# Chunk 0 of a state-space decoder: both sums on TensorE, every second B product on VectorE, keys and values inside the schedule

### What is the reference?

```python
# x: (4, 1024, 512) f32, ctx: (4, 64, 512)
h   = x + mamba(rmsnorm(x, norm1))            # 1024 channels, 16 states
h   = h + (silu(xn @ w1.T) * (xn @ w2.T)) @ w3.T
x   = layernorm(x + h)
x   = layernorm(x + cross_attention(x, ctx))  # temperature from the first scores
x   = layernorm(x + lora_ffn(x))              # 8 experts, top 2

# the scan inside mamba
dA  = exp(dt[b,l,d] * A[d,n]);  dBu = dt[b,l,d] * B[b,l,n] * u[b,l,d]
h_t = dA_t * h_(t-1) + dBu_t
y   = sum_n(h[b,l,d,n] * C[b,l,n]) + u * D
# keys and values of cross attention
K = ctx @ Wk.T + bk;  V = ctx @ Wv.T + bv
```

### Which lines change?

1. Keys and values become units ("key", "value") at the head of the y stream, with ranks like all others. x is loaded first, then the constants, then three mixer weights, then the context and its weights.
2. In chunk 0, PE adds both blocks of a step (VectorE adds none), and the term u * D of block 0 comes from PE too.
3. In chunk 0, VectorE makes s1 for the odd steps from 3 on (31 of 64); GpSimd makes the others.
4. PHASE has a value for each chunk and stream instead of two, LOOK has other values, and the scheduler frees the four mixer banks for the other streams once the last chunk's turn_out is done. In the scheduler's model the exp and the scan of a step are two parts each.

```diff
+def dve_first(c, k):
+    return c == 0 and k % 2 == 1 and k > 2
...
+        if k + 1 < STEPS and dve_first(c, k + 1):
+            got.append(("first", c, k + 1))
         got.append(("step", c, k))
...
 def y_plan():
-    got = []
+    got = [("key", 0, c4) for c4 in range(KC)] + [("value", 0, b) for b in range(BATCH)]
...
-PHASE = {"y": (6.12, 6.26), "s": (7.49, 7.0), "x": (9.46, 7.8)}
+PHASE = {'y': (6.12, 6.01, 6.206, 6.132, 6.127, 6.01, 6.132, 6.01), 's': (7.437, 6.89, 7.686, 6.881, 7.587, 6.627, 6.484, 6.736), 'x': (8.786, 7.926, 8.998, 8.055, 8.453, 7.926, 9.282, 7.057)}
...
+            if u == ("turn_out", CHUNKS - 1):
+                free.update({k: end for k in RING_F})
...
-LOOK = {"m": 0.25, "l": 0.1, "x": 0.09, "y": 0.3, "s": 0.3}
+LOOK = {'m': 0.162, 'l': 0.065, 'x': 0.046, 'y': 0.288, 's': 0.3}
...
             load_x(0)
+            for dst, src in ((ident[:, :], A["identity"]), (e64[:, :], A["e64"]), (w_ra[:, :, :], A["w_ra"]),
...
             for m in range(3):
                 load_mix(0, m)
+            sp.dma_start(ctxT, A["ctxT"].rearrange("p (c k) -> p c k", c=KC)).then_inc(s.ctx_in, 16)
+            sp.dma_start(res[:, 1], A["wk"]).then_inc(s.ctx_in, 16)
+            sp.dma_start(res[:, 2], A["wv"]).then_inc(s.ctx_in, 16)
...
-            sp.wait_ge(s.kv_stored, 16 * 2 * BATCH)
-            load_kv(0)
...
+                elif kind == "first":
+                    dve.wait_ge(s.dtu_ready, c * PAIRS + i // NS + 1)
+                    dve.wait_ge(b_in[i % 3], 16 * (c * len(range(i % 3, STEPS, 3)) + i // 3 + 1))
+                    if c * STEPS + i >= 4:
+                        summed(dve, c * STEPS + i - 4)
+                    V.tensor_tensor(hb[:, i % 4], dtu[:, :, :], bc[:, 0, i % 3].unsqueeze(1).broadcast_to([P, 2, CH]), ALU.mult
+                                    ).then_inc(s.s1_dve, 1)
-                elif kind == "sum":
+                elif kind == "sum" and c:
...
                 elif kind == "sum":
                     p, n = divmod(i, NS)
-                    key = ("yp", c, p, 1)
...
+                    for jj in (1,) if c else (0, 1):
+                        key = ("yp", c, p, jj)
+                        dst = ps[:, 2 + jj]
...
+                        pe.wait_ge(s.s3_done, c * STEPS + i + 1)
+                        ins = M(dst, ident[:, :], hb[:, i % 4, jj], start=False, stop=n == NS - 1)
```

More of the change, by code:

```diff
@@ L3 @@
 from concourse import mybir
+import itertools
 from contextlib import ExitStack
@@ L188, in m_parts @@
         for k in (0, 1, 2) if i == 0 else (i + 2,) if i + 2 < STEPS else ():
-            part(POOL, 2.35, ("du", c, k // NS), ("sum", c, k - 4), name=("s1", c, k))
+            if not dve_first(c, k):
+                part(POOL, 2.35, ("du", c, k // NS), ("sum", c, k - 4), name=("s1", c, k))
         for k in (0, 1) if i == 0 else (i + 1,) if i + 1 < STEPS else ():
-            part(ACT_, 1.35, ("scan", c, k - 1), ("sp4", c, 2 * (k // NS) + 1), name=("exp", c, k))
+            for jj in range(2):
+                part(ACT_, 0.68, ("scan", c, k - 1, jj), ("sp4", c, 2 * (k // NS) + 1), name=("exp", c, k, jj))
         if c % 2 == 0:
-            part(ACT_, 0.2, ("scan", c, i), name=("saved", c, i))
+            part(ACT_, 0.2, ("scan", c, i, 1), name=("saved", c, i))
         if i % NS == 0:
-            part(ACT_, 1.1, ("gate", c, i // NS - 1), name=("yp", c, i // NS))
-        part(DVE, 2.5, ("s1", c, i), ("exp", c, i), name=("scan", c, i))
-        part(POOL, 2.35, ("scan", c, i), ("saved", c, i), name=("s3", c, i))
+            part(ACT_, 1.1 if c else 0.5, ("gate", c, i // NS - 1), name=("yp", c, i // NS))
+        for jj in range(2):
+            part(DVE, 1.25, ("s1", c, i), ("exp", c, i, jj), name=("scan", c, i, jj))
+        part(POOL, 2.35, ("scan", c, i, 1), ("saved", c, i), name=("s3", c, i))
+    elif kind == "first":
+        part(DVE, 1.45, ("du", c, i // NS), ("sum", c, i - 4), name=("s1", c, i))
     elif kind == "sum":
-        part(DVE, 0.75, ("s3", c, i), ("yp", c, i // NS))
-        part(PE, MM if i % NS else 2 * MM, ("s3", c, i), ("yp", c, i // NS), ("gate", c, i // NS - 1), name=("pe", c, i))
+        if c:
+            part(DVE, 0.75, ("s3", c, i), ("yp", c, i // NS))
+        part(PE, (MM if i % NS else 2 * MM) * (1 if c else 2), ("s3", c, i), ("yp", c, i // NS), ("gate", c, i // NS - 1), name=("pe", c, i))
     elif kind == "gate":
@@ L217, in mine @@
         return (u, len(got) - 1)
-    if kind == "z":
+    if kind == "key":
+        part(PE, 2 * MM, ("proj", 0), takes=(u,))
+        part(ACT_, 0.5, mine(), gives=(u,))
+    elif kind == "value":
+        part(PE, 4 * MM, ("proj", 0), takes=(u,))
+        part(DVE, EV, mine(), gives=(u,))
+    elif kind == "z":
         part(PE, 4 * MM, ("zg", c, i - 1), ("yp", c, i // 2), takes=(u,))
@@ L269, in parts @@
     elif kind == "sc1":
-        part(PE, TURN, ("query", c, last), ("kv", b), takes=(u,))
+        part(PE, TURN, ("query", c, last), ("kv", b), ("value", 0, BATCH - 1), takes=(u,))
     elif kind == "mx":
@@ L399, in schedule @@
             share[name][u[1]] = share[name].get(u[1], 0.0) + sum(p[1] for p in got)
-            key = 0 if name == "m" else 1 if name == "l" else u[1] + PHASE[name][u[1] % 2] + share[name][u[1]] / WORK[name]
+            key = 0 if name == "m" else 1 if name == "l" else u[1] + PHASE[name][u[1]] + share[name][u[1]] / WORK[name]
             by_eng = {}
@@ L550, in loads @@
         elif kind == "step":
-            at = DONE[("s3", c, i - 1)] if i else DONE[("s1", c, 0)]
+            at = max(DONE[("s3", c, i - 1)], DONE[("s1", c, i)]) if i else DONE[("s1", c, 0)]
         elif kind == "out":
@@ L567, in loads @@
             got.append((start + 9 + 8 * i, 2, ("mix_load", c, W_END - 1 + i)))
-    for b in range(1, BATCH):
-        got.append((DONE[("woa", 2 * b - 3, TT - 1)] + 1 if b > 1 else 1.0, 2, ("kv_load", b)))
+    kept = DONE[("value", 0, BATCH - 1)]
+    got += [(kept, 2, ("kv_store", 0)), (kept + 4, 2, ("kv_load", 0)), (kept + 5, 2, ("kv_load", 1))]
+    for b in range(2, BATCH):
+        got.append((DONE[("woa", 2 * b - 3, TT - 1)] + 1, 2, ("kv_load", b)))
     got.sort(key=lambda r: r[:2])
@@ L687, in decoder_layer @@
         zt = spt[:, 1]
+        dgz = hm[:, FG - 1, 0:256].rearrange("p (r q) -> p r q", r=2)
+        ctxT = xw[:, 0:1024].rearrange("p (c k) -> p c k", c=KC)
+        kT = qT[:, 0].rearrange("p (c k) -> p c k", c=KC)
+        vR = qT[0:KEYS, 1:3].rearrange("p a (b d) -> p (a b) d", d=DM)
         def sp_e(j):
@@ L700, in decoder_layer @@
         v_dram = nc.dram_tensor("v_dram", (BATCH, KEYS, DM), f32, kind="Internal").ap()
-        names = """const_in ctx_in zeroed act_consts dve_consts kv_full kv_out v_out kv_stored x_in ss_ready sd_ready rstd_ready
-        dg_ready conv_done th_ready u_ready proj_stored w_ready t_ready l_ready dtu_ready s1_ready st_saved s3_done
+        names = """const_in ctx_in zeroed act_consts dve_consts kv_stored x_in ss_ready sd_ready rstd_ready
+        dg_ready conv_done th_ready u_ready proj_stored w_ready t_ready l_ready dtu_ready s1_ready s1_dve st_saved s3_done
         sum_done pe_summed d_ready d_used zt_ready o_used xr_in res_in ss2_ready sd2_ready rstd2_ready dg2_ready t1_ready hg_mid mark ln_var ln_sd
@@ L762, in at_least, with first_done @@
                 eng.wait_ge(sem_, value)
+        firsts = [(divmod(n, STEPS)) for n in range(CHUNKS * STEPS)]
+        on_dve = list(itertools.accumulate(int(dve_first(c, k)) for c, k in firsts))
+        def first_done(eng, n):
+            if n >= 0 and dve_first(*divmod(n, STEPS)):
+                eng.wait_ge(s.s1_dve, on_dve[n])
+            elif n >= 0:
+                eng.wait_ge(s.s1_ready, n + 1 - on_dve[n])
         def summed(eng, n):
             c, k = divmod(n, STEPS)
-            eng.wait_ge(s.sum_done, n + 1)
+            if c:
+                eng.wait_ge(s.sum_done, n + 1 - STEPS)
+            elif k % NS == NS - 1:
+                filled(eng, ("yp", c, k // NS, 0))
             if k % NS == NS - 1:
@@ L777, in _ @@
         def _(sp):
[L778 to L789, removed]
             def load_mix(c, m):
@@ L841, in load_b @@
                 n = c * STEPS + k
-                at_least(sp, s.s1_ready, n - 2)
+                first_done(sp, n - 3)
                 sp.dma_start(bc[:, 0, k % 3], bc_dram[c % 2, k % NS].partition_broadcast(P)).then_inc(b_in[k % 3], 16)
@@ L868, in load_kv @@
                                  ).then_inc(kv_in[r], 16)
[L871 to L879, removed]
@@ L880, in _, with store_kv @@
-            load_x(0)
+            def store_kv():
+                for c4 in range(KC):
+                    emptied(sp, ("key", 0, c4))
+                for b in range(BATCH):
+                    emptied(sp, ("value", 0, b))
+                for c4 in range(KC):
+                    sp.dma_start(k_dram[:, c4].rearrange("b p k -> p b k"), kT[:, c4].rearrange("p (b k) -> p b k", b=BATCH)
```

(71 more changed lines are left out.)

### Where does the old version spend its time?

The page is one execution under the profiler, slowest core; times in us unless marked ns, Lnnn a source line. Parts: engine busy times, 40 slices in busy tenths (PEclk is TensorE's granted clock), DMA queues, the critical chain, the costliest instruction groups (busy, mean ns, idle before and its releaser), DMA issues.

```text
span 4234.6 us, 36098 instructions
## 1 busy us (share of the span) xinstructions
PE 3678.8 (87%) x9848; PEld 1746.2 (41%) x9848; DVE 2507.1 (59%) x3319; ACT 2173.1 (51%) x5186; POOL 2491.3 (59%) x1100
## 2 busy tenths in 40 slices
PE   6555999799979998999989998999989999999577
PEld 3111433343434345554334335554334435554254
DVE  2676378747774886248774786347774787322211
ACT  3453445554565556455556457365556457341543
POOL 0999199819982996119981997209990998200000
PEclk9555999899989998999989999999989999999788
DMA  4333245324433452125442443225442443112000
GB/s 151 109 115 112 84 159 161 128 93 152 165 123 105 151 167 97 63 75 179 157 134 79 160 159 115 70 61 171 156 138 79 151 162 132 55 55 80 10 30 20
DMA packets 221267, 483.17 MB, mean 114 GB/s; under 512 B 31884, under 2 KB 32268, under 8 KB 220812
## 3 DMA queue, kind: packets, MB, share of 16 engines
q1 hardware_dynamic: 221068, 480.87, 34.8%
HBM read 470.82 MB, written 9.96 MB: 114 GB/s over the span
## 4 chain that ended last, share of the span: by engine, by line
PE 44%; POOL 5%; DVE 5%; ACT 5%; issue 3%; POOLq 0%; ACTq 0%; DVEq 0%
PE ps L1490 24%; PE ps L1579 4%; PE ps L1591 4%; POOL hb L961 4%; PE ps L1548 3%; DVE hb L1296 2%; PE ps L1624 2%; POOL hb L951 2%; PE ps L1658 1%; PE ps L1670 1%; ACT ps L1171 1%; PE ps L1687 1%; PE ps L1700 1%; PE ps L1541 1%; PE ps L1651 1%
## 5 line engine op out<-in xcount | busy, mean ns | idle before, releaser
L951 POOL TENSOR_TENSOR hb<-dtu,bc 128x1024 f32<-128x1024 f32 x512 | 1206.4, 2358 | 114.1 <-PE ps L1591 77.8
L961 POOL TENSOR_TENSOR hb<-hb,bc 128x1024 f32<-128x1024 f32 x512 | 1206.7, 2357 | 97.0 <-issue 45.8
L1490 PE MATMUL ps<-fT,wden 128*128 128x512 f32 x2304 | 1037.9, 598 | 17.5 <-DVE hm L1334 6.0
L1010 ACT ACTIVATE ps<-dt,a_neg 128x512 f32<-128x512 f32 x1024 | 691.3, 689 | 641.1 <-DVE hb L1296 635.6
L1591 PE MATMUL ps<-hb,ident 128*128 128x512 f32 x1024 | 621.1, 698 | 277.5 <-POOL hb L961 275.1
L1490 PEld LDWEIGHTS ps<-fT,wden 128*128 128x128 f32 x2304 | 438.4, 192 | 572.5 <-issue 569.2
L1296 DVE TENSOR_TENSOR_SCAN hb<-ps,state,hb 128x512 f32<-128x512 f32 x512 | 626.7, 1266 | 34.8 <-ACT ps L1010 21.7
L1296 DVE TENSOR_TENSOR_SCAN hb<-ps,hb 128x512 f32<-128x512 f32 x512 | 595.8, 1205 | 16.0 <-POOL hb L951 10.6
L1305 DVE TENSOR_TENSOR ps<-ps,hb 128x512 f32<-128x512 f32 x512 | 355.6, 695 | 377.2 <-POOL hb L961 376.1
L1579 PE MATMUL ps<-wden,hm 128*128 128x512 f32 x1024 | 478.2, 613 | 13.8 <-DVE res L1350 10.2
L1490 PE MATMUL ps<-xnT,wmix 128*128 128x512 f32 x1024 | 464.3, 603 | 10.1 <-ACT xnT L1034 7.8
(11 more groups left out here) (193 smaller groups left out, 3891.7 us busy)
## 6 DMA issues: line engine op xcount, KB each, us to landing
bc<-bc_dram SPq DMA_DIRECT2D x1024, 256.0 KB, 3.5
wden<-in_w SPq DMA_DIRECT2D x192, 512.0 KB, 3.6
wmix<-in_w_mix SPq DMA_DIRECT2D x96, 512.0 KB, 3.6
watt<-in_w_qof SPq DMA_DIRECT2D x32, 512.0 KB, 4.4
xm<-in_x SPq DMA_DIRECT2D x8, 1024.0 KB, 5.3
res<-in_x SPq DMA_DIRECT2D x8, 1024.0 KB, 6.6
wden<-in_w_qof SPq DMA_DIRECT2D x16, 512.0 KB, 3.9
out<-res SPq DMA_DIRECT2D x8, 1024.0 KB, 4.4
```

The lines of the kernel that those rows point to most:

```text
L951: TTn(hb[:, k % 4], dtu[:, :, :], bc[:, 0, k % 3].unsqueeze(1).broadcast_to([P, 2, CH]), ALU.mult).then_inc(s.s1_ready, 1)
L961: TTn(hb[:, k % 4], hb[:, k % 4], bc[:, 1, k % 3].unsqueeze(1).broadcast_to([P, 2, CH]), ALU.mult).then_inc(s.s3_done, 1)
L1010: A_(dst, dt[:, p % 2, jj], ACT.Exp, scale=a_neg[:, j, n:n + 1]).then_inc(full_of(key), 1)
L1490: ins = M(dst, a, b, start=start and n == 0, stop=stop and n == len(pairs) - 1)
```

### How long did it take before?

| what | before |
|---|---|
| time, median of 3 | 4237.48 us (4236.95 to 4242.27) |
| the profiled execution, its time | 4236.39 us |
| its span | 4234.6 us |
| mean granted TensorE clock | 0.911 |
| PE busy | 3678.8 us (87%) |
| DVE busy | 2507.1 us (59%) |
| ACT busy | 2173.1 us (51%) |
| POOL busy | 2491.3 us (59%) |

### What did the forecast say?

The prediction took GpSimd to bound chunk 0 and TensorE to set the pace from 1400 to 3900 us. Its sum was 4237 - 37 (head) - 50 (chunk 0) - 20 (ranks, banks) = 4130 us, range 4085 to 4170.

### Faster or slower?

Run time went down by 1.8%.

| what | before | after |
|---|---|---|
| time, median of 4 | 4237.22 us | 4163.59 us |
| lowest to highest | 4231.54 to 4242.27 | 4155.26 to 4166.73 |
| span of the profiled execution | 4234.6 us | 4159.0 us |
| mean granted TensorE clock | 0.911 | 0.938 |
| PE busy | 3678.8 us | 3674.8 us |

The ratio of the times is 0.9824, with a 95% interval of 0.9804 to 0.9844: the kernel is 1.8% faster, 74 us.

What follows compares the result with a forecast made beforehand.

Steps and rivals of the forecast that it cites:

- three terms: Whole kernel: 37 us saved at the head, 50 in chunk 0's scan, 20 by new ranks and freed banks.
- The head: Kernel start: x requested first, so the norm can start near 12 us instead of 49.55, saving 37 us.
- The clock: Chunk 0: TensorE's doubled sums, 237 us at the present clock, fit only if the denser stream raises it to 0.95.
- The scan of chunk 0: Chunk 0: at 3.7 to 4 us a step the scan takes about 260 us, saving 50.
- the ring of buffers: Chunk 0's scan: the ring of four buffers, like GpSimd and VectorE, asks for 3.7 to 4 us a step.
- The main idea: Chunk 0: GpSimd is the bound at 302 us; 31 of 128 products leave it, 73 us less, about 230 left.
- an earlier start is kept whole behind chunk 0: Behind chunk 0: TensorE's work is unchanged, so all time gained by an earlier start stays gained.
- The new ranks: Near 4000 us: new ranks and four freed banks take some of TensorE's idle 31%, 20 us, the least certain term.
- The strongest way to a slower kernel: Chunk 0 and behind: low clock, late sums delay the ring, ranks open holes; 4250 us, chance of slower 0.04.

### Why was the prediction right, and which steps were not?

The time, 4163.59 us, lies in the range of 4085 to 4170, at its upper end; the forecast of 4130 took off 107 us and 74 came. That the sum still fell into the range owes something to its width: of its three terms the first was right, the second came at half its size, and the third was near its number, 16 us for 20, for a reason that the forecast did not have, which is luck.

**The head, 37 us forecast: right.** x was moved ahead of the constants, and the first norm began at 13.4 us instead of 49.6. At the first product of chunk 0 the kernel was 35.4 us ahead. No run takes this part of the change out by itself; its worth is read from the start times, and in every kernel with the new head this product came at 75 to 77 us, in both kernels with the old one at 111. The key and value matmuls found idle TensorE time, mostly at 64 to 82 us.

**The clock: right in kind.** The forecast needed the denser stream of sums to raise TensorE's clock, and put it at 0.95. It stood at 0.63 in the middle of the scan before and at 0.88 after, with busy time up from 56 to 65 in 100 us. Over the whole scan it was 0.58 before and 0.89 after; with both sums on TensorE and all products back on GpSimd it was 0.79, and with one sum a step on TensorE again, beside VectorE's products, 0.61. So the second sum is what raised it. It did not shorten the scan by itself: at 0.79 the scan took 321.9 us. The Trainium skill, in "TensorE: Matmul & The Clock Gate", section "HAM oscillation — how this bites in real kernels", names gaps in TensorE's work as what lets the clock fall; the traces agree in the main: TensorE was idle 48% of the scan before and 47% with one sum a step, and 32% in the changed kernel and 31% with the products on GpSimd. That the last two differ in clock, 0.89 and 0.79, is not told by the idle share.

**The scan of chunk 0, 50 us forecast: 24.2 came. This is the mis-sized term.** The forecast gave VectorE's 31 products the time that its 64 sums had taken, 45 us, and left GpSimd with about 230 us. VectorE's products took 65.7 us, 2.12 each, while one that met no GpSimd product took 1.20; and GpSimd's products with C grew from 2.35 to 2.67 us, 20 us in all, so that GpSimd was busy 255 us. Both multiply two SBUF operands and ran one after the other where they met: a VectorE product that began inside one of GpSimd's ended 1.1 us behind its end, in 24 of 25 cases. With the product cut to a sixteenth of its columns the scan took 271.7 us instead of 289.8. That run takes out the whole product, the 45 us that were forecast as well as what came on top, so up to 18 us of the missing 26 come from this cost. The rest, 8 us or more, is not assigned to one cause. In that run GpSimd was busy 232 us, as forecast for it, and the scan still took 272: waits for the sums and for state copies remain (33.0 us of VectorE and 11.0 of GpSimd). Here the forecast was thin as well: it asked 3.7 to 4 us a step, while its own loads of 230 and 220 us over 64 steps give 3.6 and 3.4, and for the ring of buffers it had no working. The main idea, that moving products off GpSimd is the source, holds: with all products back on GpSimd the scan took 321.9 us, and with the sums back on VectorE 328.2. Each half alone gains nothing in the scan, which took 314.0 us before.

**That an earlier start is kept whole behind chunk 0: it failed as a rule.** It came true only with the new ranks. TensorE's work behind chunk 0 is the same, but its order is fixed ahead by the ranks, and ranks chosen for another start gave an order that leaves it waiting. With the old ranks in the changed kernel, 56.4 us of lead at chunk 0's output matmuls had shrunk to 19.5 at the last ones, and the kernel took 4221.21 us, 0.24% less than before. TensorE was idle 299 us between first and last output matmul, against 261 with the new ranks, for the same number of matmuls, and all of the difference lies behind chunk 3's first output matmul (177 against 138 us).

**The new ranks, 20 us forecast near 4000 us: the place and the kind were wrong.** The end, from the last output matmul on, went from 561 to 557 us only, and 12 us came from the stretch before it. These 12 us are not idle time saved: TensorE was idle 261 us there against 255 before, and busy 18 us less (2975 against 2993) for the same number of records; no run shows why. What the ranks do is keep the lead: beside the rest of the change they are worth some 57 to 63 us (4221.21 with the old ones, 4163.59 with the new; the kernel before, measured beside each, differs by 5), and in the kernel before they cost 38 (4273.6 against 4235.84).

The strongest way to a slower kernel, that sums on TensorE would hold the ring and new ranks open holes, did not happen: the scan got shorter, and the ranks that made the kernel before 0.9% slower did no such thing here.

The main cause of the measured 74 us is thus that TensorE's dense part starts 59.6 us earlier, 35.4 by the new head, with x first and keys and values out of the way, and 24.2 by the split scan, and that ranks chosen for this start keep the lead, of which the old ones lost 37 us. The other 16 us came behind chunk 0, and their cause stays open, as does why a given set of ranks fits, beyond how much TensorE idles. The scheduler's finer model of the exp and the scan stood in every version of the changed kernel, so its share is not known either.

### What carries over to other kernels?

Count an operation that is moved between two engines beside what the other engine does at that moment: a product of two SBUF operands on VectorE cost 1.20 us where it waited for nothing and up to 3.41 where it began inside one of GpSimd's, 2.12 in the mean, and GpSimd paid as well. Where two engines are both near full, moving one kind of work may gain nothing until another kind is moved the other way. With a static order of many streams, a lead won early can be lost again (56.4 us became 19.5) unless the ranks that make the order are chosen anew for it; test new ranks by themselves in the old kernel before giving them a worth of their own (here 38 us slower).

### What was not expected of the hardware?

VectorE's product and GpSimd's excluded each other for whole instructions (3.04 us and 3.33 us where they met, 1.20 and 2.35 where not), while VectorE's scans, with one operand in PSUM, kept their 1.20 us. Nearly all meetings in chunk 0 have one form. Of 25 VectorE products that began inside one of GpSimd's, 24 ended 1.1 us behind its end, and each of the 23 GpSimd products that took more than 2.45 us ended 2.2 us behind the end of one of VectorE's.

One meeting breaks the order of the starts. GpSimd's product at 91.75 us took 4.27 us, and VectorE's, begun 0.85 us later, only 1.21:

```profile
91.75 4.27 POOL L1002 TENSOR_TENSOR hb<-hb,bc 128x1024 f32<-128x1024 f32 x1
```

```profile
91.41 1.27 DVE L1382 TENSOR_TENSOR qT<-ps,hm 64x512 f32<-64x512 f32 x2
92.60 1.21 DVE L1346 TENSOR_TENSOR hb<-dtu,bc 128x1024 f32<-128x1024 f32 x1
```

GpSimd's ended 2.2 us behind VectorE's here too, so it seems to have given way although it is shown as begun first. A wait for that product alone would make 3.6 us at most. From 91.41 to 92.68 VectorE added the bias to the values of two batch entries, from PSUM; whether that held GpSimd up was not found. With all products on GpSimd, one of its products, begun at 84.61 us, ran beside such an addition and took 2.36 us.
